# One-off blocks of a group moved between chunks, and the last residual shared by two engines, in a fused attention and FFN block

### What does this kernel compute?

```python
mod = (silu(c) @ wmod)                    # six rows of 256 per batch: sa, ca, ga, sb, cb, gb
ga, gb = sign(ga) * max(|ga|, 0.25), sign(gb) * max(|gb|, 0.25)
h = layernorm(x) * (1 + ca) + sa
q, k, v = elu(h @ Wq + bq) + 1, elu(h @ Wk + bk) + 1, h @ Wv + bv
kv, k_sum = einsum(k, v), k.sum(rows)     # per head
x = x + ga * ((q @ kv / (q . k_sum + 1e-6)) @ Wo + bo)
h = layernorm(x) * (1 + cb) + sb
hidden = h @ W1 + b1
act = relu(hidden + 0.1 * (cos(theta) * w_re + sin(theta) * w_im) * w_im * sin(theta + 0.1 * hidden))
x = x + gb * (act @ W2 + b2)
```

### Which lines change?

Three things change. Inside a window, many one-off blocks move to another turn, or to another place within their turn, on all four engines: on TensorE the two halves of the attention output now stand together in turn 1, the transposes of the normalised group four ahead in turn 2, both key-value sums together in turn 2, and the down product directly behind the up product in every turn. In the prologue, four products that were issued as loops under one semaphore are issued in parts, each with its own wait and increment, in the same order. At the end, the first half of the last output is scaled as soon as its own rows are done; GpSimd adds the residual to that half and VectorE to the other, and each half has a store of its own.

```diff
@@ -323,8 +324,15 @@
                 if left >= 1:
                     sp.wait_ge(z_s, 2 * G + 4)
                     load_gb(b + 1)
-                sp.wait_ge(y_out, TPG * (G + 2))
-                sp.dma_start(out_v[b, :, TPG:ROWS, :], xr[:, b % XR, TPG:ROWS, :]).then_inc(x_out1, 16)
+                if left == 0:
+                    last = TPG + TPG // 2
+                    sp.wait_ge(y_out, TPG * (G + 1) + TPG // 2)
+                    sp.dma_start(out_v[b, :, TPG:last, :], xr[:, b % XR, TPG:last, :]).then_inc(x_out1, 16)
+                    sp.wait_ge(y_last, 1)
+                    sp.dma_start(out_v[b, :, last:ROWS, :], xr[:, b % XR, last:ROWS, :]).then_inc(x_out1, 16)
+                else:
+                    sp.wait_ge(y_out, TPG * (G + 2))
+                    sp.dma_start(out_v[b, :, TPG:ROWS, :], xr[:, b % XR, TPG:ROWS, :]).then_inc(x_out1, 16)
...
@@ -470,32 +478,36 @@
                 late = int(not do_a)
                 for f in range(FC):
                     c = C + f
-                    if f == 3 and not first:
-                        residual(G - 1, *((b, 0) if g else (b - 1, 1)))
-                    if f == 6 and do_b and do_next(b, g):
-                        q_times_ksum(J + 1, b + 1, g)
                     if f > 0:
                         add_bias(c - 1, f - 1)
                     elif not first:
                         add_bias(c - 1, FC - 1)
+                    if f == 5 and do_kv:
+                        feature_q(H - 1, b + LEAD - 1 if g == 0 else b + LEAD, 1 - g)
+                    if f == 2 + late and do_b:
+                        rstd_b(J)
+                    if f == 2 and not first:
+                        residual(G - 1, *((b, 0) if g else (b - 1, 1)))
+                    if f == 7 and do_b and do_next(b, g):
+                        q_scale(J + 1, b + 1, g)
+                    if f == 1 and do_a:
+                        pre_add(H, b + LEAD, g)
+                    if f == 5 and do_b and do_next(b, g):
+                        q_times_ksum(J + 1, b + 1, g)
+                    if f == 6 and do_b:
+                        post_add(J, bj, gj)
                     if f == 0 and do_a:
                         rstd_a(H)
-                    if f == 1 and do_a:
-                        pre_add(H, b + LEAD, g)
-                    if f == 6 and do_kv:
-                        feature_q(H - 1, b + LEAD - 1 if g == 0 else b + LEAD, 1 - g)
-                    if f == 7 and do_b:
-                        post_add(J, bj, gj)
-                    if f == 3 + late and do_b:
-                        rstd_b(J)
                     if f == 1 and do_kv:
                         feature_k(H - 1)
-                    if f == 6 and do_b and do_next(b, g):
-                        q_scale(J + 1, b + 1, g)
 
             windows(window)
             add_bias(GROUPS * FC - 1, FC - 1)
-            residual(GROUPS - 1, BATCH - 1, 1)
+            gp.wait_ge(post_s, 2 * GROUPS)
+            gp.wait_ge(z_s, 2 * GROUPS - 1)
+            for t in range(TPG // 2):
+                place = xr[:, (BATCH - 1) % XR, TPG + t, :]
+                gp.tensor_tensor(place, zv[:, t, :], place, ALU.add).then_inc(y_out, 1)
 
...
@@ -657,40 +669,40 @@
                 late = int(not do_a)
                 for f in range(FC):
                     c = C + f
-                    if f == 5 + late and do_b:
-                        h2_high(J, 1, 1 - g)
                     if f == 0 and do_kv:
                         negative_part(H - 1, 2)
+                    if f == 6 and do_a:
+                        negative_part(H, 0)
                     if f == 0 and do_kv:
                         negative_part(H - 1, 3)
+                    if f == 3 and do_a:
+                        hT_high(H, 1, g)
                     turns(c, f)
+                    if not (first and f < 2):
+                        act_high(c - 2, (f - 2) % FC, first and f < 4)
+                    if f == 0 and do_kv:
+                        copy_v(H - 1, 1)
+                    if f == 1 and do_kv:
+                        exps(H - 1, 0)
+                    if f == 2 and do_a:
+                        hT_high(H, 0, g)
+                    if f == 1 and do_kv:
+                        exps(H - 1, 1)
                     if f == late and do_b:
                         copy_qT(J, 0)
-                    if not (first and f < 2):
-                        act_high(c - 2, (f - 2) % FC, first and f < 4)
+                    if f == 4 + late and do_b:
+                        h2_high(J, 0, 1 - g)
+                    if f == late and do_b:
+                        copy_qT(J, 1)
+                    if f == 4 + late and do_b:
+                        h2_high(J, 1, 1 - g)
+                    if f == 6 and do_a:
+                        copy_v(H, 0)
+                    if f == 6 and do_a:
+                        negative_part(H, 1)
+                    sine(c, f)
                     if f == 5 and g == 0 and not is_last(b):
                         copy_prep(b + 1, J)
-                    if f == 6 and do_a:
-                        copy_v(H, 0)
-                    if f == 3 and do_a:
-                        hT_high(H, 0, g)
-                    if f == 6 and do_a:
-                        negative_part(H, 0)
-                    if f == 4 + late and do_b:
-                        h2_high(J, 0, 1 - g)
-                    if f == 1 and do_kv:
-                        exps(H - 1, 0)
-                    if f == 3 and do_a:
-                        hT_high(H, 1, g)
-                    if f == 0 and do_kv:
-                        copy_v(H - 1, 1)
-                    if f == 7 and do_a:
-                        negative_part(H, 1)
-                    if f == late and do_b:
-                        copy_qT(J, 1)
-                    if f == 1 and do_kv:
-                        exps(H - 1, 1)
-                    sine(c, f)
...
@@ -1004,55 +1016,67 @@
                 late = int(not do_a)
                 for f in range(FC):
                     c = C + f
+                    if f == 5 and g == 0 and not is_last(b):
+                        read_kv(b + 1)
+                    if f == 0 and g == 1 and not is_last(b):
+                        gate_m(b + 1)
+                    if f == 0 and do_kv:
+                        add_qk_row(H - 1, 3, b + LEAD - 1 if g == 0 else b + LEAD)
+                    if f == 4 and do_a:
+                        hT_low(H, 1, g)
                     if f == 1 and do_a:
                         apply_a(H, bh, g)
-                    if f == 0 and do_kv:
-                        add_qk_row(H - 1, 3, b + LEAD - 1 if g == 0 else b + LEAD)
+                    if f == 4 + late and do_b:
+                        apply_b(J, bj, gj)
+                    if f == 7 and do_a:
+                        add_qk_row(H, 1, bh)
+                    if f == 7 and do_b and do_next(b, g):
+                        normaliser(J + 1)
+                    if f == 3 and do_a:
+                        hT_low(H, 0, g)
+                    if f == 5 + late and do_b:
+                        h2_low(J, 0, 1 - g)
+                    if f == 2 + late and do_b:
+                        add_x(J, 1, bj, gj)
                     if f == 0 and do_a:
                         stats_a(H, bh, g)
-                    if f == 7 and do_b and do_next(b, g):
-                        normaliser(J + 1)
-                    if f == 4 and do_a:
-                        hT_low(H, 1, g)
-                    if f == 1 and g == 1 and not is_last(b):
-                        gate_m(b + 1)
-                    if f == 4 + late and do_b:
-                        apply_b(J, bj, gj)
-                    if f == 5 and g == 0 and not is_last(b):
-                        read_kv(b + 1)
-                    if f == 7 and do_a:
-                        add_qk_row(H, 1, bh)
+                    if f == 2 + late and do_b:
+                        stats_b(J, 1, bj, gj)
                     if f == 5 + late and do_b:
-                        h2_low(J, 0, 1 - g)
+                        h2_low(J, 1, 1 - g)
+                    if f == 6 and do_a:
+                        add_qk_row(H, 0, bh)
                     if not (first and f == 0):
                         add_sine(c - 1, (f - 1) % FC)
-                    if f == 3 + late and do_b:
-                        stats_b(J, 1, bj, gj)
+                    fraction(c, f)
                     if f == 2 and not first:
                         gate_out(G - 1, before[0])
-                    if f == 5 + late and do_b:
-                        h2_low(J, 1, 1 - g)
-                    fraction(c, f)
+                    if f == 7 and do_a:
+                        add_qk_row(H, 2, bh)
                     if not (first and f < 2):
                         act_low(c - 2, (f - 2) % FC)
-                    if f == 6 and do_a:
-                        add_qk_row(H, 0, bh)
-                    if f == 3 and do_a:
```

(130 more changed lines are left out.)

### What did one profiled run look like?

How to read it: one execution, slowest core, us unless ns; L and a number is a source line. 1 busy time by engine, 2 the same in 40 slices (tenths; PEclk the granted TensorE clock), 3 DMA queues, 4 the chain that set the end, 5 groups by cost and what they waited for, 6 DMA issues and landing times.

```text
span 706.5 us, 11714 instructions
## 1 busy us (share of the span) xinstructions
PE 666.9 (94%) x4133; PEld 593.5 (84%) x4133; DVE 558.3 (79%) x1111; ACT 459.3 (65%) x746; POOL 455.3 (64%) x515
## 2 busy tenths in 40 slices
PE   5997599999999999999999999999999999899995
PEld 3786488898989889888989889898989898788884
DVE  5837588787897888787897888888797866998973
ACT  2366276676858586676858577686758676565652
POOL 2063665777757766877757766877766765857442
PEclk9989699999999999999999999999999999999998
DMA  6503110020020102020020102010000001010000
GB/s 212 175 1 110 47 67 1 8 68 1 26 72 24 53 0 97 9 63 6 8 91 23 53 1 98 8 53 18 7 32 22 31 1 39 2 38 6 32 31 31
DMA packets 13562, 29.45 MB, mean 42 GB/s; under 512 B 1376, under 2 KB 8624, under 8 KB 12608
## 3 DMA queue, kind: packets, MB, share of 16 engines
q1 hardware_dynamic: 13360, 28.64, 12.0%
q10 hardware_dynamic: 144, 0.06, 0.0%
HBM read 20.25 MB, written 8.45 MB: 41 GB/s over the span
## 4 chain that ended last, share of the span: by engine, by line
PE 55%; DVE 23%; ACT 10%; issue 6%; POOL 3%; DMA 1%; ACTq 0%; POOLq 0%; DVEq 0%
PE U L1064 5%; PE U L1066 5%; PE U L1065 5%; PE Y L1064 5%; PE Y L1065 5%; PE Y L1066 5%; PE Q L1066 4%; PE Q L1065 4%; PE Q L1064 4%; DVE a_lo L917 3%; ACT er L527 3%; DVE wk L904 3%; DVE zv L928 2%; DVE xn_b L891 2%; DVE hT_lo L814 2%
## 5 line engine op out<-in xcount | busy, mean ns | idle before, releaser
L423 POOL TENSOR_SCALAR wk<-wk,cst 128x512 f32<-128x512 f32 x128 | 93.7, 733 | 149.5 <-DVE wk L911 148.7
L1064 PE MATMUL Y<-w_hi,a_hi 128*128 128x256 f32 x512 | 147.3, 288 | 3.5 <-DVE a_lo L917 3.4
L1066 PE MATMUL Y<-w_hi,a_lo 128*128 128x256 f32 x512 | 144.8, 283 | 0.0
L1065 PE MATMUL Y<-w_lo,a_hi 128*128 128x256 f32 x512 | 144.6, 282 | 0.0
L575 ACT ACTIVATE nt<-U,cst 128x512 int32<-128x512 f32 x128 | 87.7, 685 | 67.6 <-PE U L1066 67.5
L581 ACT ACTIVATE wk<-wk,cst 128x512 f32<-128x512 f32 x128 | 92.5, 723 | 49.3 <-DVE wk L904 49.1
L911 DVE SCALAR_TENSOR_TENSOR wk<-wk,gcoef,U 128x512 f32<-128x512 f32 x128 | 94.3, 736 | 32.5 <-ACT wk L581 32.2
L917 DVE SCALAR_TENSOR_TENSOR a_lo<-wk,a_hi 128x512 fp32r<-128x512 f32 x128 | 109.4, 854 | 7.4 <-ACT a_hi L589 7.4
L904 DVE SCALAR_TENSOR_TENSOR wk<-U,nt 128x512 f32<-128x512 f32 x128 | 87.1, 681 | 32.0 <-ACT nt L575 32.0
L1064 PE MATMUL U<-h_hi,w_hi 128*128 128x512 f32 x256 | 107.5, 420 | 3.7 <-DVE wk L911 3.3
L1064 PEld LDWEIGHTS Y<-w_hi,a_hi 128*128 128x128 f32 x512 | 96.7, 189 | 10.0 <-DVE a_lo L917 6.1
(11 more groups left out here) (166 smaller groups left out, 1537.2 us busy)
## 6 DMA issues: line engine op xcount, KB each, us to landing
out<-xr SPq DMA_DIRECT2D x16, 512.0 KB, 2.6
xr<-in_L_attn_x SPq DMA_DIRECT2D x7, 1024.0 KB, 4.7
xr<-in_L_ffn_W SPq DMA_DIRECT2D x2, 1024.0 KB, 6.6
qk_b<-full_rows SPq DMA_DIRECT2D x7, 256.0 KB, 4.0
xr<-in_L_attn_x SPq DMA_DIRECT2D x2, 512.0 KB, 5.8
q_ring<-in_L_wmod SPq DMA_DIRECT2D x1, 1024.0 KB, 9.0
ga_b<-full_rows SPq DMA_DIRECT2D x8, 128.0 KB, 2.7
bv_b<-full_rows SPq DMA_DIRECT2D x8, 128.0 KB, 3.0
```

Source lines behind the costliest of these rows:

```text
L423: gp.tensor_scalar(wk[:, f % 4, :], wk[:, f % 4, :], 1.0, cst[:, c // FC // GPB, FC + f:FC + f + 1], ALU.mult, ALU.add).then_inc(tb_s, 1)
L1064: pe.matmul(out, a[0], b[0], start=first, stop=False)
L1065: pe.matmul(out, a[0], b[1], start=False, stop=False)
L1066: return pe.matmul(out, a[1], b[0], start=False, stop=last)
```

### How fast was the old version?

| | |
|---|---|
| time, median of 3 runs | 707.79 us (706.39 to 708.04) |
| the profiled execution: its own time, its span | 708.3 us, 706.5 us |
| PE busy (matmuls on TensorE) | 666.9 us, 94% of the span |
| DVE (VectorE), ACT (ScalarE), POOL (GpSimd) busy | 558.3, 459.3, 455.3 us |
| chain that ended last, by engine | PE 55%, DVE 23%, ACT 10%, issue 6%, POOL 3% |

### What happened to the run time?

Change in run time: -0.91%.

The kernel after took 701.01 us (median), 0.9909 of the time before with an interval of 0.9889 to 0.9929: 6.4 us less, between 5.0 and 7.9.

The account below looks back on a forecast made before the run. The prediction took TensorE to bound the windows. It summed 2.4 us for the end and 1 us for two waits to 3.4 us, less a little for new stalls: 704.7 us, range 702.3 to 708.0.

Parts of the forecast that it names:

- The full windows have almost nothing to win: Full windows, TensorE busy 37.78 of 38.00 us: almost nothing to win, 1 us for the xn_b and kf waits together.
- The waits for a_lo and wk in the last four, light windows: TensorE's 6.7 us of waits, mostly in the light last windows: may move either way, counted as zero.
- The new end wins 2.4 us: Last output's scaling, additions and stores: work ends near 700.7 instead of 703.41, one more store issue costs 0.3: 2.4 us won.
- The prologue's split: Prologue, four products issued in parts: the order is kept, so zero gain.
- Slower, if the copies ahead of the sine hold the up product: ScalarE copies hold the up product 0.5 us in 14 windows: 7 us lost, about 711.4 us; slower given 0.10.

### Why was the prediction half right?

The main cause of the 6.4 us is a pair of moves that pay in full only together, with the new end beside them. One half is the earlier transposes of the group four ahead and the earlier statistics and rstd of the second norm. The other is VectorE's order in turn 2, where the fraction now goes ahead of the scaling of the last group's output, so that VectorE no longer stands idle behind a down product. The moved groups alone took the kernel to 705.15 us (ratio 0.9976), the order alone slowed it to 710.93 (1.0053), and the new end alone gave 704.75 (0.9971); these three add up to about no gain (1.7 + 2.1 - 3.8 us). Together they took it to 699.18 us (0.9891). The whole change with only the order undone took 706.46 us (0.9989). So most of the gain belongs to the combination.

The traces show why the two need each other. With the groups moved and the old order, VectorE comes to the scaling too early and stands idle 1.06 us behind the down product in each of the eleven full windows, which it did not do before the change. VectorE's waits in that kernel from 135 to 560 us:

```profile
DVE zv L928 <- PE Y L1066: 11.7, 11, 1.1
```

With the fraction ahead as well, no such wait is left there. With the new order and the old groups, the later scaling delays GpSimd's residual, and rstd, which stands behind the residual in GpSimd's program, delays the second norm's transposes to 0.94 us after the last pass, from 0.50. With the groups moved, rstd stands ahead of the residual, and this does not happen. What was not tried is the second attention half with its statistics and rstd, moved without the transposes of the group four ahead; whether those transposes belong to the pair is open.

- **The full windows have almost nothing to win: 1 us for the waits for xn_b (the second norm's input) and kf.** This is the term that failed. Its mechanism was named in part: xn_b came late, and its statistics now come a turn earlier. But eleven full windows won 4.6 us, of which 4.1 are the start of the second norm's transposes (0.50 us after the last pass before, 0.12 after). Three errors stand behind it. The row of waits said 2.3 us for xn_b and I counted 1 us for both waits. The row itself is short, because passes start 0.12 us apart while each counts as busy for 0.28 us, so that a wait of 0.37 us shows as 0.21. And the forecast left out VectorE's order in turn 2: with both groups moved and the old order, the full windows won only 2.8 us, and the step was still up to 0.29 us. The other wait, for kf, went from 1.1 to 0.8 us.
- **The waits for a_lo and wk in the last four, light windows: zero.** They came to two terms of opposite sign. In the last window before the change, VectorE scaled the output first and the down product waited 1.41 us for a_lo (first timeline); after it, the fraction goes first and the wait is 0.59 us (second). The last window won 1.5 us in all.

```profile
677.57 1.29 DVE L928 TENSOR_TENSOR zv<-Y,gb_b 128x512 f32<-128x512 f32 x2 [1.32 <-PE Y L1066]
678.77 0.68 DVE L904 SCALAR_TENSOR_TENSOR wk<-U,nt 128x512 f32<-128x512 f32 x1
...
680.33 0.39 PE L1064 MATMUL Y<-w_hi,a_hi 128*128 128x256 f32 x1 [1.41 <-DVE a_lo L917]
```

```profile
671.17 0.69 DVE L916 SCALAR_TENSOR_TENSOR wk<-U,nt 128x512 f32<-128x512 f32 x1 [0.60 <-ACT nt L587]
671.88 1.29 DVE L940 TENSOR_TENSOR zv<-Y,gb_b 128x512 f32<-128x512 f32 x2
...
673.83 0.39 PE L1088 MATMUL Y<-w_hi,a_hi 128*128 128x256 f32 x1 [0.59 <-DVE a_lo L929]
```

  The three light windows ahead of it lost 2.6 us. They did not lose it with the moved groups, the end and the order alone (92.0 us against 92.3 before), so the loss belongs to the other moves. Putting GpSimd's late turns back won 0.7 us of it; which of the remaining moves costs the rest was not tried.
- **The new end wins 2.4 us.** Right in kind and too large by the trace: 1.4 us from the last pass to the end of the span (7.6 before, 6.2 after), and 2.1 us, between 1.3 and 2.8, when the end was changed alone. GpSimd's two additions took 1.85 us and not the 1.38 reckoned (0.72 for the first, 1.17 for the second, which ran beside VectorE's addition), and from the issue of the last store to the end of the span it took 3.4 us instead of 3.05.
- **The prologue's split: zero.** Right: alone it measured 0.9998 (0.9988 to 1.0007). The trace of the kernel after began its first window 2.7 us earlier all the same; about 1.5 us of this arose around 40 us, where TensorE's granted clock differed (below), and the rest was not traced further.
- **Slower, if the copies ahead of the sine hold the up product.** This did not happen in the full windows, where TensorE is busy for all 38.00 us of a stretch of 38.

By the traces from the first window on, the gain is 5.2 us; by the runs it is 6.4, between 5.0 and 7.9. The 1.2 us between them lie within the interval. They may be the clock of the prologue, which is not shown: runs with the same mean granted clock of 0.982 took 701.3 us on average after (three runs) and 706.2 before (22 runs, those taken beside the other kernels), which is 4.9 us.

### What carries over to other kernels?

Where one engine is saturated, read its small, repeated waits from the steps between starts and not from the idle column, and multiply them by their count. A move that frees one engine can push back another's program: the order that makes the gain here costs 0.5% by itself, since rstd stood behind the residual it delays, so moves that share such a chain are to be tried together. A reorder made for the full windows should be read again where windows are light.

### What did the runs show of the hardware?

VectorE's and GpSimd's instructions took longer beside each other. In a light window of the kernel after, an instruction of 128x64 elements took 1.94 us while GpSimd added two tiles; before the change it took 0.20 us with GpSimd idle. First after, then before:

```profile
631.47 2.52 POOL L401 TENSOR_TENSOR xr<-xr,gz_b 128x512 f32<-128x512 f32 x2
632.10 1.94 DVE L872 TENSOR_SCALAR nre<-nrm 128x64 f32<-128x64 f32 x1
```

```profile
638.82 0.20 DVE L860 TENSOR_SCALAR nre<-nrm 128x64 f32<-128x64 f32 x1
```

At the end of the kernel after, GpSimd's second addition, beside VectorE's, took 1.17 us, and its first 0.72; before the change, with VectorE idle, four took 2.76 us, 0.69 each. The Trainium skill, "SBUF — State Buffer", section "Who interferes with whom", says that the two engines share a pair of ports and that, for VectorE's two-port modes, whichever instruction is issued first holds the pair to its end while the other engine is blocked. The first trace agrees that VectorE was blocked: its short instruction ended at 634.04 us, 0.05 us after the second of GpSimd's additions. Which mode it ran in no row shows, and the second trace shows a delay of about 0.5 us without telling what held the addition.

TensorE's granted clock in the prologue differs between executions of the same instructions. Between 36 and 45 us it was 0.62 before and 0.81 after, with TensorE busy throughout. The split is not the reason: with the end alone changed, so with the old prologue, it was 0.81, and with the order undone, so with the new prologue, 0.62. It was at its lower level (half) from about 37 us on in both, until about 43 us in one and 40 in the other:

```profile
36.00:45.00 9.00, 9.00 (x41) 8.16 (x41) 2.36 (x9) 5.50 (x8) 8.17 (x8) 0.62 0.00 0
```

```profile
36.00:45.00 9.00, 9.00 (x55) 8.37 (x55) 2.61 (x8) 5.11 (x7) 8.55 (x8) 0.81 0.00 0
```

The first rows are of the kernel before, the second of the kernel after. Since the split alone changed no time, two single traces of this kernel should be compared from the first window on.
